# Attention with a relation mask: the v projection in two steps of 512 columns instead of four of 256

### What does this kernel compute?

```python
q = (src @ Wq + bq).reshape(Bb, Nn, h, dh).transpose(0, 2, 1, 3)
k = (src @ Wk + bk).reshape(Bb, Nn, h, dh).transpose(0, 2, 1, 3)
scores = jnp.einsum('bhid,bhjd->bhij', q, k) / np.sqrt(dh)
attn = jax.nn.softmax(scores, axis=-1)
out = jnp.zeros_like(q)
for r in range(Wv.shape[0]):
    v_r = (src @ Wv[r] + bv[r]).reshape(Bb, Nn, h, dh).transpose(0, 2, 1, 3)
    mask = (adj_matrix == r)[:, None]
    out = out + jnp.einsum('bhij,bhjd->bhid', attn * mask, v_r)
attn_out = out.transpose(0, 2, 1, 3).reshape(Bb, Nn, Dm) @ Wo + bo
```

### What does the change do?

In the fast form each projection step takes two key chunks, one into each half of `misc` (2 x 256 columns), and one addition of 512 columns reads both. The steps stand at the ends of units 0 and 1, where chunks 0 and 2 stood; the steps that held chunk 1 (end of unit 0, behind the scores) and chunk 3 (end of unit 2) are gone. The general form is left as it was.

```diff
+        VC = 1 if general else 2
+        VL = CH // VC
...
             def take_v(n, p, c, first=False):
-                dve.wait_ge(v_done, n * CH + c + 1)
+                dve.wait_ge(v_done, n * VL + c + 1)
...
+                else:
+                    nc.vector.tensor_tensor(
+                        v_stat[p][:, VC * c:VC * (c + 1), :, :, 0:DH].rearrange("p c t h d -> p c (t h) d"),
+                        misc[:].rearrange("p (c m d) -> p c m d", c=VC, d=DH),
+                        bv_rows[:].rearrange("p t (a h d) -> p a (t h) d", a=1, d=DH).broadcast_to([P, VC, NV * HEADS, DH]),
+                        ALU.add).then_inc(v_ready, 1)
...
-            for c in range(CH):
+            for c in range(VL):
                 take_v(0, 0, c, True)
...
             def read_a(b, p, u, first, last):
                 if u < 2 and not last:
-                    take_v(b + 1, 1 - p, 2 * u, first)
+                    take_v(b + 1, 1 - p, 2 * u if general else u, first)
             def read_b(b, p, u, first, last):
-                if u == 0 and not last:
+                if u == 0 and not last and general:
                     take_v(b + 1, 1 - p, 1, first)
                 if u == 1 and not first:
                     normalise(b - 1, 1)
-                if u == 2 and not last:
+                if u == 2 and not last and general:
                     take_v(b + 1, 1 - p, 3, first)
...
             def project_v(n, c):
-                nc.tensor.matmul(misc[:, 0:NV * D], xT[:, c * P:(c + 1) * P],
-                                 wv[:].rearrange("p t n -> p (t n)"), start=True, stop=True).then_inc(v_done, 1)
+                for k in range(VC):
+                    m = VC * c + k
+                    last = nc.tensor.matmul(misc[:, k * NV * D:(k + 1) * NV * D], xT[:, m * P:(m + 1) * P],
+                                            wv[:].rearrange("p t n -> p (t n)"), start=True, stop=True)
+                last.then_inc(v_done, 1)
...
             def misc_a(b, u, first, last, b2):
-                v = V0 + (b + 1) * CH
+                v = V0 + (b + 1) * VL
...
                 if u == 1 and not last:
-                    pe.wait_ge(v_ready, v + 2)
-                    project_v(b + 1, 2)
+                    pe.wait_ge(v_ready, v + VL // 2)
+                    project_v(b + 1, VL // 2)
...
             def misc_b(b, u, first, last, b2):
-                if u == 0 and not last:
+                if u == 0 and not last and general:
                     pe.wait_ge(v_ready, v + 1)
                     project_v(b + 1, 1)
                 if u == 1 and not first:
                     if not last:
-                        pe.wait_ge(v_ready, v + 3)
+                        pe.wait_ge(v_ready, v + (3 if general else VL))
                     turn_out(b - 1, 1)
-                if u == 2 and not last:
+                if u == 2 and not last and general:
...
                     project_v(b + 1, 3)
```

More of the change, by code:

```diff
@@ L521, in take_v @@
                 t0 = 1 if general else 0
-                nc.vector.tensor_tensor(v_stat[p][:, c, t0:T, :, 0:DH],
-                                        misc[:, 0:NV * D].rearrange("p (t h d) -> p t h d", t=NV, d=DH),
-                                        bv_rows[:].rearrange("p t (h d) -> p t h d", d=DH), ALU.add).then_inc(v_ready, 1)
+                if general:
+                    nc.vector.tensor_tensor(v_stat[p][:, c, t0:T, :, 0:DH],
+                                            misc[:, 0:NV * D].rearrange("p (t h d) -> p t h d", t=NV, d=DH),
+                                            bv_rows[:].rearrange("p t (h d) -> p t h d", d=DH), ALU.add).then_inc(v_ready, 1)
+                else:
[4 more added lines that the diff above has]
+                        ALU.add).then_inc(v_ready, 1)
             def take_nat(n, g, k):
@@ L800, in _ @@
                 project_v(0, c)
-            pe.wait_ge(v_ready, V0 + CH)
+            pe.wait_ge(v_ready, V0 + VL)
             for k in range(NMASK):
@@ L880, in misc_a @@
                     if not last:
-                        pe.wait_ge(v_ready, v + 4)
+                        pe.wait_ge(v_ready, v + VL)
                     project_out(b - 1)
```

### What does the profiler show before the change?

One profiled execution on the slowest core, in us unless ns is written; L12 is line 12 of the kernel. 1 busy time (PEld: TensorE's weight loads), 2 busy tenths in 40 slices (PEclk: granted clock), 3 DMA queues, 4 the chain that ended last, 5 costly groups with the idle time before them and its releaser, 6 DMA issues. The chain is left out here.

```text
span 1314.7 us, 23522 instructions
## 1 busy us (share of the span) xinstructions
PE 1176.8 (90%) x7244; PEld 599.6 (46%) x7244; DVE 952.5 (72%) x2174; ACT 757.3 (58%) x1129; POOL 627.0 (48%) x460
## 2 busy tenths in 40 slices
PE   5599999999999999999999959999569999999995
PEld 2133333323333333333333326777436767777674
DVE  2588888887888888888889755554268787877852
ACT  2366666667666666756675535555146666656651
POOL 4165656656565666656665435554001323233242
PEclk9999999999999999999999989999779999999998
DMA  4916526553753565365436021221322322233110
GB/s 108 149 46 109 99 91 111 90 103 79 136 88 88 96 104 98 94 112 88 100 76 115 22 73 63 96 96 48 105 79 82 99 87 96 72 96 103 56 49 25
DMA packets 88188, 115.83 MB, mean 88 GB/s; under 512 B 9665, under 2 KB 61249, under 8 KB 88129
## 3 DMA queue, kind: packets, MB, share of 16 engines
q1 hardware_dynamic: 88128, 115.12, 39.0%
HBM read 81.54 MB, written 33.55 MB: 88 GB/s over the span
## 5 line engine op out<-in xcount | busy, mean ns | idle before, releaser
L332 POOL TENSOR_TENSOR masked_f<-probs_f,maskT_f 128x1024 f32<-128x1024 f32 x128 | 272.8, 2131 | 277.5 <-DVE masked_f L562 111.4
L531 DVE TENSOR_REDUCE row_max_f<-nat_ps_f 128x1 f32<-128x512 f32 x512 | 327.2, 683 | 81.7 <-PE nat_ps_f L750 79.2
L432 ACT ACTIVATE probs_f<-st_ps_f 128x1024 f32<-128x1024 f32 x256 | 251.2, 1023 | 85.6 <-PE st_ps_f L763 84.3
L750 PE MATMUL nat_ps_f<-k_stack_f,q_stack_f 96*128 96x512 bf16 x512 | 169.9, 396 | 39.8 <-DVE row_max_f L531 18.5
L562 DVE TENSOR_TENSOR masked_f<-probs_f,maskT_f 128x1024 f32<-128x1024 f32 x128 | 171.9, 1343 | 5.7 <-issue 3.4
L780 PE MATMUL out_ps_f<-masked_f,v_stat_f 128*32 128x512 f32 x1024 | 141.9, 604 | 3.3 <-POOL masked_f L332 3.3
L750 PEld LDWEIGHTS nat_ps_f<-k_stack_f,q_stack_f 96*128 96x128 bf16 x512 | 40.1, 98 | 216.1 <-DVE row_max_f L531 144.0
L780 PE MATMUL out_ps_f<-probs_f,v_stat_f 128*32 128x512 f32 x1024 | 138.1, 612 | 0.4
L763 PE MATMUL st_ps_f<-q_stack_f,k_stack_f 99*128 99x512 bf16 x512 | 134.4, 381 | 0.4
L1647 DVE SCALAR_TENSOR_TENSOR g_tm<-g_a_ps,g_col,g_a 128x512 f32<-128x512 f32 x128 | 86.8, 741 | 25.3 <-ACT g_col L1473 17.0
L1486 ACT ACTIVATE g_E<-g_tm,g_neg_top 128x512 f32<-128x512 f32 x128 | 90.6, 710 | 25.1 <-issue 12.1
(11 more groups left out here) (154 smaller groups left out, 1903.5 us busy)
## 6 DMA issues: line engine op xcount, KB each, us to landing
adj_in_f<-in_adj SPq DMA_DIRECT2D x16, 1024.0 KB, 5.2
g_neg<-neg SPq DMA_DIRECT2D x32, 512.0 KB, 3.3
part<-qk_part_f SPq DMA_DIRECT2D x16, 768.0 KB, 3.2
q_stack_f<-part SPq DMA_DIRECT2D x96, 128.0 KB, 6.3
k_stack_f<-part SPq DMA_DIRECT2D x96, 128.0 KB, 6.9
neg<-neg_out_f SPq DMA_DIRECT2D x16, 512.0 KB, 10.5
x_in_f<-in_x SPq DMA_DIRECT2D x16, 256.0 KB, 2.8
attn<-attn_sb_f SPq DMA_DIRECT2D x16, 256.0 KB, 2.0
```

Of the source, the lines that this page charges most:

```text
L332: nc.gpsimd.tensor_tensor(masked[:, u % 2, 2:4, :], probs[:, u % 2, 2:4, :], maskT[p][:, 0, u % CH, :].rearrange("p (a n) -> p a n", a=1). ...
L432: nc.scalar.activation(probs[:, u % 2, 2 * pair:2 * pair + 2, :], st_ps[:, 2 * pair:2 * pair + 2, :], ACT.Exp, scale=SCALE).then_inc(exp_d ...
L531: nc.vector.tensor_reduce(row_max[:, g, k // 2, c:c + 1], nat_ps[:, j, :], AX_X, ALU.max).then_inc(nat_used, 1)
L750: nc.tensor.matmul(nat_ps[:, j, :], q_stack[p][0:KROWS, h, c * P:(c + 1) * P], k_stack[p][0:KROWS, h, :], start=True, stop=True).then_inc( ...
```

### How fast was the old version?

| | |
|---|---|
| median of 3 runs | 1315.0 us (1314.76 to 1315.46) |
| profiled execution, its own time | 1316.58 us |
| its span in the trace | 1314.7 us |
| granted TensorE clock, mean | 0.977 |
| TensorE busy | 1176.8 us (90%) |
| VectorE busy | 952.5 us (72%) |
| ScalarE busy | 757.3 us (58%) |
| GpSimd busy | 627.0 us (48%) |

### Did it help?

The kernel now needs 0.51% more time.

The kernel became slower: 1321.68 us (median of 20 runs) against 1314.87 us of the kernel before, a ratio of 1.0051 with a 95% interval from 1.0040 to 1.0061, that is 5.3 to 8.0 us. A second set of runs gave 1322.77 against 1314.76 us, 1.0053 (1.0038 to 1.0068). The ratio leaves out one run on each side that lies far above its others, 1338.0 us of the change (granted clock 0.931) and 6402 us of the kernel before.

The account below looks back on a forecast made before the run. VectorE and TensorE were taken to pace each other in the attention stage. +0.54 - 0.21 = +0.33 us per batch over 15 batches made +5 us, with below 1 us saved at the start: 1320 us, range 1310 to 1325 us.

Parts of the forecast that it names:

- The moved projection: Fourth projection of a batch, now behind the third and ahead of unit 2's scores: everything there begins about 0.54 us later.
- The freed place: Where the fourth projection stood, before the transposes awaiting VectorE's split of the maxima: TensorE had slack, so it gives nothing back.
- The second projection: In the attention stage, it moves from one dense place of TensorE to another; counted as nothing.
- 0.21 us given back by the wider additions and the one removed behind the split: VectorE, per batch: two wide additions for four narrow, and no fourth addition behind the split, return about 0.2 us.
- The sum: Attention stage, per batch: +0.54 us for the later start less 0.21 us on VectorE, +0.33 us.
- the forecast of +5 us: Whole kernel: +0.33 us per batch for the 15 batches that prepare a next one.

### Why was the prediction right, and where it was not?

The forecast was slower, 1320 us in a range from 1310 to 1325 us; 1321.7 us was measured. The main cause is the one it named: the projection of the fourth key chunk was moved ahead of the scores of unit 2, into a stretch in which VectorE waits for TensorE, and the place it left was one where TensorE waits for VectorE anyway. Two runs show it. With the last two chunks paired there and the first two left single, the kernel took 1322.0 us against 1315.0 us, a batch 0.51 us longer. With the whole change kept, but that pair put behind the scores of unit 3, where the fourth projection used to stand, it took 1308.8 us, a batch 0.49 us shorter than in the kernel before and 0.77 us shorter than with the change. The width of the additions is not the cause: with two narrow ones in each place of a wide one the kernel took 1321.6 us, as long as with the change.

- **The moved projection, forecast at 0.54 us a batch.** Right in mechanism, a little too large. In the change's own timeline it adds 0.43 us (0.97 us instead of 0.54 us from the third projection's start to the scores), and none of it is regained: from those scores to the transposes of the split maxima 7.69 us pass in both kernels. Without the first pair, a batch is 0.51 us longer.
- **The freed place returns nothing.** Right: those 7.69 us are the same with the fourth projection in between and without it. The wait before the transposes was smaller than the forecast read it, though: the 1.20 us are those of the weight loads, while the matmuls were idle for 0.29 us. With the change they wait 1.72 and 0.81 us.
- **The second projection, counted as nothing. This step failed.** It sat where TensorE's weight loads waited 0.23 us for the first addition. Put right behind the first projection, it has no such wait, and the third projection follows the first 5.84 instead of 6.06 us later. With two narrow additions in place of each wide one this is still 5.90 us, so 0.16 of the 0.22 us belong to the place and 0.06 us to the width. With the first two chunks paired alone a batch was 0.15 us shorter, 1314.0 against 1315.0 us, a difference in time that the runs do not settle (ratio 0.9988 to 1.0006).
- **0.21 us given back by the wider additions and the one removed behind the split. Mis-sized.** With two narrow additions in each place of a wide one a batch was 0.1 us longer, so the width was worth 0.1 us at most. The removed addition behind the split gave nothing: from the transposes to the next gather of probabilities 5.47 us pass with it and without it, and VectorE's idle time before its next row maximum grew from 0.35 to 0.56 us. The forecast took 0.741 us for 512 columns from another operation; it was 0.690 us. The Trainium skill, VectorE: DVE Perf Modes, in its section on the TRN2 errata, gives an fp32 `tensor_tensor` addition of N columns as (N+151)/0.96 ns. The trace agrees for both widths, 0.424 us at 256 and 0.690 us at 512.
- **The sum.** Forecast +0.33 us a batch, measured +0.28 us, but not from the same terms: 0.43 us for the moved projection, less 0.22 us up to the third one, plus 0.06 to 0.08 us lost around the mask transposes, which the change does not touch and for which no cause is shown. The misses nearly cancel, which is luck.
- **The clock, not foreseen.** The batches make 3.6 us of the 6.7 us by which the two kernels differ. The rest goes with the granted TensorE clock: the runs with a mean of 0.978 or more are 4.4 us apart (1319.1 and 1314.7 us), the others 7.3 us (1322.6 and 1315.3 us). A batch with a stretch at the lower clock is 1.4 to 1.6 us longer in the changed kernel; the trace of a run of 1318.9 us has one such batch, that of a run of 1325.3 us four. By the batches alone the forecast of +5 us would have been too high; that it came out near the measured time owes something to chance. Whether the change itself brings more of these stretches was not settled.

### What carries over to other kernels?

Work that is moved has a price at both ends: read who waits for whom where it will stand and where it stood. Here the place of one pair of projections with its addition was worth 0.77 us a batch: in front of scores that VectorE was waiting for, the added projection cost 0.43 us, and between scores and transposes that wait for VectorE anyway, two of them cost no more than 0.02 us. An addition has its place too: a wide one behind those transposes cost 0.19 us, a narrow one nothing. Joining two small steps into one paid 0.22 us where a wait of one engine for the other fell between them; the engine time saved on VectorE, 5 us in all, paid at most 0.1 us a batch by itself, although its busy share was 72%.

### What did the runs show of the hardware?

Two additions of 256 columns right behind one another take 0.75 us on VectorE from the first start to the last end, where one alone is recorded with 0.424 us and one of 512 columns with 0.690 us. Neighbours overlap by some 0.10 us (0.848 - 0.75), so joining them saves 0.06 us and not the 0.16 us that the durations of single ones suggest.

The granted clock falls to half, 1.2 instead of 2.4 GHz, in equal batches sometimes and sometimes not. Busy times by window of the longer execution of the change:

```profile
281.00:284.00 3.00, 2.11 (x25) 1.12 (x26) 1.75 (x5) 2.28 (x4) 1.97 (x1) 1.00 0.00 0
284.00:287.00 3.00, 2.14 (x8) 0.50 (x6) 2.97 (x4) 2.76 (x4) 1.79 (x2) 0.97 0.61 250
287.00:289.00 2.00, 1.97 (x10) 0.24 (x10) 0.80 (x2) 0.83 (x1) 0.50 (x1) 0.50 0.10 29
289.00:290.00 1.00, 1.00 (x10) 0.16 (x10) 0.39 (x1) 0.00 (x0) 0.00 (x0) 0.50 0.91 225
```

The first busy time is TensorE's: 2.11 and 2.14 us of 3 us each, stretches in which it waits for VectorE's split of the maxima and for row maxima, idle for at most 0.66 us at a time; then the clock is at 0.50 while the gather runs. The kernel before has the same at 285 to 288 us. All thirteen such stretches of the seven traces lie at this place of a batch, between 16 and 11 us ahead of the next batch's turning back of the output in unit 2: behind the second split of the batch and ahead of the first v projection, where the change edits nothing. The Trainium skill, TensorE: Matmul & The Clock Gate, in its part on the HAM clock gate, has two states, half rate and full rate, and says that activity releases the lower one. The trace agrees as far as the two levels go. Why one batch drops and the next, equal one does not, no run here shows.
